# A graph-attention kernel on 8 cores: the calls of four engines in another order, with the projections of two tiles interleaved over the heads

**Profiler page.** How to read it: one execution, slowest core, us unless ns; L and a number is a source line. 1 busy time by engine, 2 the same in 40 slices (tenths; PEclk the granted TensorE clock), 3 DMA queues, 4 the chain that set the end, 5 groups by cost and what they waited for, 6 DMA issues and landing times. The chain is left out here.

```text
span 108.1 us, 2085 instructions; the slowest of 8 cores (106.3 to 108.1 us)
## 1 busy us (share of the span) xinstructions
PE 98.5 (91%) x702; PEld 91.1 (84%) x702; DVE 82.9 (77%) x247; ACT 79.7 (74%) x168; POOL 57.8 (53%) x51
## 2 busy tenths in 40 slices
PE   4599999999999999999999999999999999899600
PEld 4599996999699999799999999999999998669300
DVE  3469347986899779799693599793997789987991
ACT  4244329799998989899359999878798766838860
POOL 4064406439789899659403559952078771056000
PEclk9999999999999999999999999999999999999995
DMA  2989999997000000000000000000000002000025
GB/s 33 263 165 331 262 314 318 329 356 297 24 0 6 3 0 0 0 6 0 0 0 0 0 0 6 0 0 0 0 9 3 0 0 100 0 0 0 6 108 183
DMA packets 3195, 8.44 MB, mean 78 GB/s; under 512 B 360, under 2 KB 624, under 8 KB 2928
## 3 DMA queue, kind: packets, MB, share of 16 engines
q1 hardware_dynamic: 3168, 8.29, 24.9%
q10 hardware_dynamic: 16, 0.01, 0.1%
HBM read 7.25 MB, written 1.05 MB: 77 GB/s over the span
## 5 line engine op out<-in xcount | busy, mean ns | idle before, releaser
L327 POOL TENSOR_TENSOR h_lo<-h_full,h_hi 128x512 fp32r<-128x512 f32 x16 | 21.1, 1324 | 18.9 <-ACT h_hi L405 17.5
L1316 PE MATMUL ps<-Wo_hi,h_hi 128*128 128x256 f32 x64 | 17.0, 292 | 0.2 <-ACT h_hi L405 0.2
L1317 PE MATMUL ps<-Wo_lo,h_hi 128*128 128x256 f32 x64 | 16.3, 282 | 0.0
L1289 PE MATMUL ps<-Y_hi,W_hi 128*128 128x256 f32 x48 | 12.7, 292 | 0.0
L1316 PEld LDWEIGHTS ps<-Wo_hi,h_hi 128*128 128x128 f32 x64 | 12.1, 188 | 0.4 <-issue 0.4
L847 DVE SCALAR_TENSOR_TENSOR h_full<-h_full,ps 128x512 f32<-128x512 f32 x16 | 10.8, 683 | 2.0 <-ACT h_full L485 1.7
L1290 PE MATMUL ps<-Y_hi,W_lo 128*128 128x256 f32 x48 | 12.2, 281 | 0.0
L1317 PEld LDWEIGHTS ps<-Wo_lo,h_hi 128*128 128x128 f32 x64 | 12.1, 189 | 0.1
L1322 PE MATMUL ps<-Wo_hi,h_lo 128*128 128x256 f32 x64 | 11.8, 289 | 0.0
L480 ACT ACTIVATE h_full<-ps 128x512 f32<-128x512 f32 x16 | 9.4, 595 | 3.1 <-PE ps L1297 3.0
L485 ACT ACTIVATE h_full<-h_full,ones 128x512 f32<-128x512 f32 x16 | 11.4, 721 | 0.2
(11 more groups left out here) (141 smaller groups left out, 287.4 us busy)
## 6 DMA issues: line engine op xcount, KB each, us to landing
place_x<-in_x_nodes SPq DMA_DIRECT2D x3, 512.0 KB, 13.2
place_xT<-in_x_cols SPq DMA_DIRECT2D x4, 256.0 KB, 9.3
place_Wo<-in_W_out SPq DMA_DIRECT2D x1, 1024.0 KB, 10.1
xr<-in_x_rows SPq DMA_DIRECT2D x1, 1024.0 KB, 18.1
place_W<-in_W SPq DMA_DIRECT2D x3, 256.0 KB, 5.4
out<-xr SPq DMA_DIRECT2D x3, 256.0 KB, 2.0
w_sb<-in_w SPq DMA_DIRECT2D x1, 512.0 KB, 13.9
rows_sb<-in_rows SPq DMA_DIRECT2D x1, 384.0 KB, 14.3
```

The source lines that it names most:

```text
L327: g_.tensor_sub(h_lo[:, h], h_full[:, h], h_hi[:, h].bitcast(F32)).then_inc(h_lo_s, 1)
L1289: mm(place, W_hi[:, h, ft, o], Y_hi[:, ft, h], start=ft == 0 and ot == 0, stop=False)
L1316: mm(place, h_hi[:, h, n], Wo_hi[:, h * OT + i], start=h == 0 and i == 0, stop=False)
L1317: mm(place, h_hi[:, h, n], Wo_lo[:, h * OT + i], start=False, stop=False)
```

**Old kernel.**

| | before |
|---|---|
| time, median of 3 executions | 109.41 us (109.35 to 109.65) |
| span of the profiled execution, slowest core | 108.1 us (the cores lie at 106.3 to 108.1) |
| TensorE busy | 98.5 us (91%) in 702 matmuls |
| VectorE busy | 82.9 us (77%) |
| ScalarE busy | 79.7 us (74%) |
| GpSimd busy | 57.8 us (53%) |
| mean granted TensorE clock of that core | 0.987 |

**Reference program.**

```python
def _gat_heads(x, adj, W, a):          # x [B,N,F], W [H,F,O], a [H,2O]
    O = W.shape[-1]
    Wh = jnp.einsum('bnf,hfo->bhno', x, W)
    f1 = jnp.einsum('bhno,ho->bhn', Wh, a[:, :O])
    f2 = jnp.einsum('bhno,ho->bhn', Wh, a[:, O:])
    e = f1[:, :, :, None] + f2[:, :, None, :]
    e = jnp.where(e > 0, e, LEAKY_ALPHA * e)
    e = jnp.where(adj[None, None] > 0, e, NEG_INF)
    attn = jax.nn.softmax(e, axis=-1)
    return jnp.einsum('bhnm,bhmo->bhno', attn, Wh)

h = jax.nn.elu(_gat_heads(enc_inputs, adj, W_heads, a_heads))     # 4 heads
h = jnp.transpose(h, (0, 2, 1, 3)).reshape(B, N, -1)
out = jax.nn.elu(_gat_heads(h, adj, W_out[None], a_out[None])[:, 0])
y = jnp.maximum(out @ w1 + b1, 0.0) @ w2 + b2 + out
gnn = (y - mean(y)) / jnp.sqrt(var(y) + LN_EPS) * ln_gamma + ln_beta
x = _layernorm(x + gnn, axis=-1)
```

**Modification.** The lists of calls at the ends of the blocks of GpSimd, ScalarE, VectorE and TensorE are put in another order. No call is added or dropped, no function is edited, and the transfers are issued in the order of before. Among what is moved: on TensorE the projections of a chunk's two tiles alternate over the heads, one warm call is moved from ahead of `a_spread` to behind it, and another to ahead of `score_spread(2)`; on VectorE `mask` comes behind `xt_low`, and near the end `spread_g2(3)`, `spread_g2(4)` and `residual_1(1)` change places with their neighbours; on ScalarE `wo_high` and `xw_copy` calls change places and `norm_act(0)` comes later. The core of the diff (indentation taken out; the middle of each list is left out):

```diff
@@ -356,45 +356,45 @@
 constants()
 w_low(0)
 w_low(1)
+zeros()
 w_low(2)
 w_low(3)
+x_low(1)
 wo_low(0)
-zeros()
+spread_late_f2(3)
 wo_low(1)
-spread_late_f2(3)
-x_low(1)
+spread_late_f2(4)
 h_low(0, 0)
 wo_low(2)
 h_low(0, 1)
 h_low(0, 2)
+wo_low(3)
 less_max(3)
-wo_low(3)
 h_low(0, 3)
-spread_late_f2(4)
 x_low(2)
+x_low(3)
...
@@ -578,57 +578,57 @@
 w_high(0)
 xt_high()
 w_high(1)
+score_weights_copy()
 w_high(2)
+xw_copy(0)
 w_high(3)
-xw_copy(0)
-score_weights_copy()
-xw_copy(1)
 scores_low(0)
 wo_high(0)
 scores_low(1)
 exp_1(0)
 exp_1(1)
 x_high(1)
+wo_high(1)
+xw_copy(1)
+xw_copy(2)
 pt_copy()
-xw_copy(2)
-wo_high(1)
 xw_copy(3)
+wo_high(2)
 exp_1(2)
-wo_high(2)
 x_high(2)
 h_exps(0, 0)
+h_ramp(0, 0)
 h_exps(0, 1)
-h_ramp(0, 0)
 pt_high(2, 0)
 pt_high(2, 1)
 h_high(0, 0)
+h_ramp(0, 1)
 h_exps(0, 2)
-h_ramp(0, 1)
 h_ramp(0, 2)
+h_high(0, 1)
 h_exps(0, 3)
-h_high(0, 1)
+h_high(0, 2)
 h_ramp(0, 3)
...
@@ -636,63 +636,63 @@
...
 o_exps(2)
 w_copy(3, 0)
-norm_act(0)
 ot_copy(2)
+scores_2(3)
 w_copy(3, 1)
-scores_2(3)
 exp_2(3)
...
 scores_2(4)
 o_exps(3)
 exp_2(4)
+norm_act(0)
 pt2_copy(4)
 ot_copy(3)
...
@@ -701,11 +701,11 @@
 warm_root()
 relu(4)
 root_1(3)
+root_2(2)
 norm_act(1)
-root_2(2)
 root_1(4)
+root_2(3)
 norm_act(2)
-root_2(3)
 root_2(4)
 
@@ -1000,9 +1000,9 @@
 
 setup()
 split_a()
-mask()
 score_weights_v(0)
 xt_low()
+mask()
 score_weights_v(1)
 score_weights_v(2)
 f_copy(0)
@@ -1014,12 +1014,12 @@
 maxima_1(1)
 scores_1(2)
 sums_1(0)
+leaky_1(2)
 inverse_z1(0)
-leaky_1(2)
+sums_1(1)
 scale_1(0)
+inverse_z1(1)
 maxima_1(2)
-sums_1(1)
-inverse_z1(1)
 scale_1(1)
 less_max_1(2)
 pt_copy()
@@ -1030,135 +1030,135 @@
...
 score_sum_2(3, 0, 1)
+spread_g2(3)
 score_sum_2(3, 0, 0)
-spread_g2(3)
 gamma_1(1)
+shift_2(0)
 maxima_2(3)
 score_sum_2(3, 1, 1)
-residual_1(1)
+spread_g2(4)
 sums_2(3)
-spread_g2(4)
 score_sum_2(3, 1, 0)
 inverse_z2(3)
+residual_1(1)
+maxima_2(4)
 stats_2(1)
-maxima_2(4)
+o_minimum(3)
 join_2(1)
-o_minimum(3)
 o_finish(3)
 sums_2(4)
 eps_2(1)
 add_out(2)
 inverse_z2(4)
 stats_1(2)
-shift_2(1)
 join_1(2)
 o_minimum(4)
 eps_1(2)
 o_finish(4)
 gamma_1(2)
+residual_1(2)
...
@@ -1432,14 +1432,14 @@
 
 warm_early(1)
 warm_scores(1)
-warm_scores(1)
 warm_early(1)
 warm_early(1)
 a_spread()
 warm_early(1)
-warm_early(1)
+warm_scores(1)
 warm_early(1)
 warm_scores(1)
+warm_early(1)
 first_product(0)
 score_weights_last()
@@ -1447,156 +1447,156 @@
 score_terms(1)
 score_spread(0)
 score_spread(1)
+warm_scores(1)
 score_spread(2)
 first_product(2)
-warm_scores(1)
+first_product(3)
+att_transpose(0)
 score_terms(2)
-att_transpose(0)
-first_product(3)
 att_transpose(1)
 score_terms(3)
 first_attend(0, 1)
 first_attend(0, 0)
 first_attend(1, 0)
 first_attend(1, 1)
+first_attend(1, 2)
 first_attend(0, 2)
-first_attend(1, 2)
 att_transpose(2)
+score_spread(3)
 first_attend(0, 3)
-score_spread(3)
 first_attend(1, 3)
 project_high(0, 0, 0)
+attend(1, 0, 0)
 project_high(0, 1, 0)
-attend(1, 0, 0)
+attend(1, 1, 0)
+project_low(0, 0, 0)
 project_low(0, 1, 0)
-project_low(0, 0, 0)
-attend(1, 1, 0)
+project_high(0, 0, 1)
 attend(1, 0, 1)
-project_high(0, 0, 1)
 project_high(0, 1, 1)
+project_low(0, 1, 1)
+project_high(0, 0, 2)
 project_high(0, 1, 2)
 attend(1, 1, 1)
-project_high(0, 0, 2)
+project_low(0, 1, 2)
 project_low(0, 0, 1)
-project_low(0, 1, 1)
-project_low(0, 1, 2)
+head_high(1, 0, 0)
 head_high(1, 1, 0)
-head_high(1, 0, 0)
-project_low(0, 0, 2)
+head_high(1, 1, 1)
...
+project_high(3, 1, 0)
+project_high(3, 1, 1)
 head_low(3, 3)
-project_high(3, 0, 0)
+project_low(3, 1, 1)
+att2_transpose(2)
 ffn_out(1)
-project_high(3, 1, 0)
-att2_transpose(2)
+project_low(3, 0, 1)
+attend_2(2)
 project_low(3, 0, 0)
-project_high(3, 1, 1)
-project_low(3, 0, 1)
-project_low(3, 1, 1)
-attend_2(2)
+project_low(3, 1, 0)
+project_high(3, 0, 2)
+project_low(3, 0, 2)
 project_high(3, 0, 1)
-project_low(3, 0, 2)
 project_high(3, 0, 3)
-project_high(3, 0, 2)
 project_low(3, 0, 3)
-project_low(3, 1, 0)
+project_low(3, 1, 2)
 project_high(3, 1, 2)
 out_transpose(2)
 project_high(3, 1, 3)
-project_low(3, 1, 2)
+score_spread_2(3)
 project_low(3, 1, 3)
-score_spread_2(3)
 ffn_in(2)
 att2_transpose(3)
 score_spread_2(4)
```

More of the change, by code:

```diff
@@ L377, in _ @@
             h_low(1, 2)
-            x_low(3)
             h_low(1, 3)
+            add_b2(0)
             h_low(2, 0)
-            add_b2(0)
             h_low(2, 1)
@@ L384, in _ @@
             add_beta()
+            inverse_1(0)
             h_low(2, 3)
-            inverse_1(0)
             h_low(3, 0)
+            h_low(3, 1)
             add_b2(1)
-            h_low(3, 1)
-            inverse_2(0)
             h_low(3, 2)
             h_low(3, 3)
+            inverse_2(0)
+            add_b2(2)
             inverse_1(1)
-            add_b2(2)
-            inverse_2(1)
             add_b2(3)
             inverse_1(2)
+            inverse_2(1)
             add_b2(4)
@@ L604, in _ @@
             h_high(0, 0)
+            h_ramp(0, 1)
             h_exps(0, 2)
-            h_ramp(0, 1)
             h_ramp(0, 2)
+            h_high(0, 1)
             h_exps(0, 3)
-            h_high(0, 1)
+            h_high(0, 2)
             h_ramp(0, 3)
-            h_high(0, 2)
             y_high(1, 0)
-            y_high(1, 1)
             wo_high(3)
             h_high(0, 3)
+            y_high(1, 1)
             exp_1(3)
@@ L621, in _ @@
             w_copy(0, 1)
-            pt_high(3, 0)
-            pt_high(3, 1)
             h_exps(1, 1)
@@ L626, in _ @@
             h_ramp(1, 1)
+            pt_high(3, 0)
+            pt_high(3, 1)
             h_exps(1, 2)
-            h_high(1, 1)
+            scores_2(0)
             h_ramp(1, 2)
             h_exps(1, 3)
-            scores_2(0)
+            h_high(1, 1)
             h_ramp(1, 3)
@@ L638, in _ @@
             pt2_copy(0)
+            exp_1(4)
             o_exps(0)
-            exp_1(4)
             h_exps(2, 0)
@@ L643, in _ @@
             ot_copy(0)
+            w_copy(1, 1)
+            h_exps(2, 1)
             h_high(2, 0)
-            h_exps(2, 1)
+            pt_high(4, 0)
             w_copy(1, 0)
@@ L648, in _ @@
             relu(0)
-            w_copy(1, 1)
+            pt_high(4, 1)
             h_exps(2, 2)
-            pt_high(4, 0)
             h_ramp(2, 2)
             h_high(2, 1)
-            pt_high(4, 1)
             h_high(2, 2)
             h_exps(2, 3)
+            h_ramp(2, 3)
+            y_high(3, 0)
             scores_2(1)
-            h_ramp(2, 3)
             exp_2(1)
-            y_high(3, 0)
+            h_high(2, 3)
+            y_high(3, 1)
             pt2_copy(1)
-            y_high(3, 1)
             o_exps(1)
-            h_high(2, 3)
             h_exps(3, 0)
             h_ramp(3, 0)
+            w_copy(2, 0)
+            w_copy(2, 1)
             h_exps(3, 1)
+            h_high(3, 0)
             h_ramp(3, 1)
-            w_copy(2, 0)
             ot_copy(1)
+            scores_2(2)
             h_exps(3, 2)
-            w_copy(2, 1)
+            h_high(3, 1)
+            exp_2(2)
+            relu(1)
             h_ramp(3, 2)
[L674 to L677, removed]
             h_exps(3, 3)
-            exp_2(2)
             h_ramp(3, 3)
+            pt2_copy(2)
             h_high(3, 2)
-            pt2_copy(2)
             h_high(3, 3)
@@ L1032, in _ @@
             pt_low(2, 1)
-            scores_1(3)
             h_finish(0, 1)
             h_finish(0, 2)
+            scores_1(3)
             leaky_1(3)
             h_finish(0, 3)
+            y_low(1, 0)
             maxima_1(3)
-            y_low(1, 0)
             y_low(1, 1)
@@ L1044, in _ @@
             h_finish(1, 0)
+            score_sum_2(0, 0, 1)
+            score_sum_2(0, 1, 1)
+            score_sum_2(0, 0, 0)
+            spread_g2(0)
+            h_finish(1, 1)
+            score_sum_2(0, 1, 0)
             pt_low(3, 0)
             pt_low(3, 1)
[L1047 to L1052, removed]
+            h_finish(1, 2)
             scores_1(4)
-            h_finish(1, 2)
+            h_finish(1, 3)
+            maxima_2(0)
             leaky_1(4)
-            h_finish(1, 3)
+            y_low(2, 0)
             maxima_1(4)
-            maxima_2(0)
-            y_low(2, 0)
+            sums_2(0)
             less_max_1(4)
-            sums_2(0)
             y_low(2, 1)
             inverse_z2(0)
+            sums_1(4)
+            inverse_z1(4)
             o_minimum(0)
             o_finish(0)
-            sums_1(4)
-            inverse_z1(4)
             scale_1(4)
@@ L1071, in _ @@
             score_sum_2(1, 0, 1)
+            score_sum_2(1, 1, 0)
             score_sum_2(1, 1, 1)
+            pt_low(4, 0)
+            pt_low(4, 1)
             spread_g2(1)
             h_finish(2, 1)
-            score_sum_2(1, 1, 0)
             h_finish(2, 2)
             add_out(0)
-            pt_low(4, 0)
-            pt_low(4, 1)
+            h_finish(2, 3)
+            stats_1(0)
             maxima_2(1)
-            stats_1(0)
```

(188 more changed lines are left out.)

**Outcome.** Slower: a run takes 9.0% more time than it did.

The changed kernel takes 119.42 us (median of four, 118.79 to 123.93), the kernel before 109.53 us. The ratio is 1.090, with a 95% interval of 1.083 to 1.098: slower by about 9.9 us. The profiled execution is the slowest of the four, 123.93 us, and the only one over 120, because one core alone, core 6, fell far behind; therefore its core 7, which is like the undisturbed cores of the other executions, is read for what all cores have in common. On core 6 the second operation of VectorE's mask (L741) took 3.05 us, where it takes 0.43 on core 7; TensorE waited 2.14 us and then ran at half clock from about 12 to 22 us.

The account below looks back on a forecast made before the run. The prediction took TensorE to bound the kernel, full from about 30 to 90 us. It summed +0.2 (warm call), -0.3 (ScalarE's order) and -0.3 (end) to -0.4 us, or 109.0 us, with a range of 108.0 to 110.2.

Parts of the forecast that it names:

- ScalarE's new order brings the second and third head's steps forward, -0.3 us: First projections, where TensorE waits 0.20 us for the first head's split: ScalarE's earlier later-head steps save 0.3 us.
- +0.2 us for the moved warm call: Start: two matmuls move from a 1.08 us gap into a full stretch, adding about 0.4 us, half given back.
- the start at -0.1 us: Start of the kernel: +0.2 us for the moved warm call and -0.3 us for ScalarE's new order, taken together.
- A full stretch that can only get stalls: About 30 to 90 us: TensorE is full, so this stretch can hardly become shorter and can get new stalls.
- 0.3 us in four places, 110.2 us: Full stretch, rival: a head's split or low part 0.3 us late in four places gives 110.2 us; slower 0.28.
- The end, -0.3 us: Kernel end: score terms taken earlier and one normalisation out of ScalarE's way, together -0.3 us.
- The last score term: Near the end: its spreading, behind a 0.88 us residual step, held TensorE 0.23 us and now goes first.

**Why the prediction was wrong.**

The prediction was 109.0 us, between 108.0 and 110.2, with 0.28 for slower; measured are 119.42 us.

The main cause of the outcome is that GpSimd's long subtractions were moved to where VectorE multiplies and adds tensors that lie in SBUF. Each of those waits until the GpSimd instruction is over, and TensorE waits for it. With the same subtraction cut into four in the changed kernel, the multiply that had grown from 0.42 to 1.93 us took 0.42 us again, although GpSimd was now busy longer. The eight cores had lain at 114.4 to 122.1 us; seven of them now lay at 110.2 to 112.4. With VectorE's mask, a constant that it builds at the start, put back to its old place as well, the kernel took 113.59 us: of the 9.0% lost, 4.2% remain. With the first half of GpSimd's new list alone in the kernel before, and nothing of the other engines changed, the kernel took 116.4 us, 6.4% more than the kernel before. One engine's order is thus enough for a loss of this size, but not all of it is the lock: an addition of GpSimd's began 3.51 us after its input there, 0.75 before, because it stood behind a subtraction that waited for ScalarE.

- *"ScalarE's new order brings the second and third head's steps forward, -0.3 us", and +0.2 us for the moved warm call: the start at -0.1 us.* This is the step that failed most. Measured on core 7, counted from the start of the span, the first projection began 3.21 us later. Of these only 0.19 lie before the score terms, so the +0.2 for the warm call came true in the sum, if by a rough working (a third of 1.48 us is 0.49 and not about 0.4); what the call alone costs, the rows don't separate from the arrival of the data. 1.16 us lie in the score stretch, nearly all of it the wait of 1.08 us for the stretched multiply; and 1.86 us lie behind it, a wait of 0.66 us and sixteen matmuls at half clock that took 3.45 us where the pace of before, 24 in 3.05 us, gives 2.03. TensorE's wait of 0.21 us for ScalarE in front of the first projection is gone, as forecast; but what ScalarE works on came 3 us later.
- *A full stretch that can only get stalls.* Right in kind, and "0.3 us in four places, 110.2 us" was the rival I named. Its size was off by a factor of four, 1.99 + 2.82 = 4.8 us on core 7, and its cause was not the one I gave: not ScalarE's heads or a late low part, but VectorE's operations beside GpSimd, above all 2.49 us for a multiply that took 1.15 before, and behind it 0.82 and later 1.21 us for the spreading of a score term that takes 0.29 when alone; TensorE waited 1.46 and 1.10 us for these two. With the subtractions in quarters the first of the waits shrank to 0.30 us and the 1.99 to 0.79; the second stayed at 1.10. TensorE's new list asks for the second of these terms ahead of a feed-forward product and no longer behind it, which should let the delay through at once; no run tests this.
- *The end, -0.3 us.* Measured 0.00: from the third run's first feed-forward product to VectorE's last operation it is 15.84 us in both kernels. The last score term no longer held TensorE, as said, but the term before it, asked for ahead of that product, took 1.04 us (0.76 before) beside an addition of GpSimd's and held it for 0.30. Behind the product TensorE waited 0.55 us for a sum of VectorE's and ended 0.40 us later, of which nothing reached the end.
- *What was not in the sum at all.* The time is that of the slowest core. The mask, moved behind a point that hangs on a transfer, meets three GpSimd operations in a row on some cores (a subtraction, then two clears that were moved there too): these two moves alone made the kernel before take 114.81 us, with some cores at 106.3 and one, where the mask took 2.87 us for 0.2, at 112.2. In the changed kernel an operation of the mask took 2.86 to 3.05 us on three of the eight cores, among them the slowest. With the mask put back in the kernel with the short subtractions, the eight cores lay at 110.5 to 111.5 us.

Beneath all of them lies one assumption: that an operation keeps its duration when its neighbours on another engine change. I took VectorE's durations from the trace and moved them about. The trace before already spoke against it: the same multiply over 128x512 took 1.15 us beside a low part of GpSimd's and 0.69 at another place, and an addition of 0.68 us took 2.12 beside a subtraction of 2.40.

What stays open: with short subtractions and the mask back, 113.59 us, 4.2% remain. Most is from the first feed-forward product of the first run to that of the third, +2.8 us, in every kernel with all four new lists, the subtractions whole or in quarters. In the trace a good part of it looks like the same lock: 1.40 us are waits of TensorE for the spreading of score terms that took 1.21 and 1.04 us, and a two-column operation stood for 1.68 us beside GpSimd's of 4.60 us, ahead of a low part that TensorE needs. No run isolates it, and part of the 2.8 us shows as no wait at all.

**What to carry to other kernels.**

Before moving calls of GpSimd or VectorE, mark in the trace which VectorE operations read two tensors of SBUF or are a `tensor_scalar`, and keep GpSimd's long operations off them, above all in a chain for which TensorE waits; where they must overlap, cut the GpSimd operation in pieces. A list of calls put back on one engine alone is a poor test of that engine, because the others' lists were made for the new one; a change that keeps every order and alters one duration, as the quarters do, says more. Price a new wait of TensorE of a microsecond early in a kernel at more than its length, as half clock may follow. A call whose place hangs on a transfer comes at another time on each core, and the slowest core sets the time: look at all of them.

**What the runs showed of the hardware.**

- A VectorE operation gets in between two GpSimd subtractions that stand in a row (the multiply at 40.20 us ended after the first of the two of 5.17 us), but the mask waited through a subtraction and two clears, 2.87 us, in one go. Why the one gets in and the other not stays open. A GpSimd clear, which only writes, holds up a `tensor_scalar`. The page "SBUF — State Buffer" of the Trainium skill, section "Who interferes with whom", counts `tensor_scalar` among those that can take both shared ports; the run agrees, with 2.87 us for 0.19.
- GpSimd pays too: its subtraction of 1.28 us took 1.45 beside a waiting VectorE operation, and with the subtraction in quarters, of 0.75 us each, the one that began with VectorE's multiply and addition (0.42 and 0.69 us, neither stretched) took 1.62.
- Short waits of TensorE bring half clock on one core and not on another. With GpSimd's first half alone, core 4 waited 0.80 and 0.66 us and had a clock of 0.52 from 24 to 26 us; core 0 of the same execution waited 0.88 and 0.66 us and kept 1.00. The sixteen matmuls behind the second wait took 3.65 us on the one and 2.02 on the other.
- With identical programs and data sizes, cores of one execution differed by 6 us (106.2 to 112.2). On the slowest the second block of W had landed 1.5 us sooner than on another (ScalarE began to round it at 5.87 us on core 2 and at 7.35 on core 3), and GpSimd then met VectorE's mask.
